# Attention values turned key-major on chip before they are stored and loaded again

## The chip, the cores and the metric

The kernel runs on one core of one Trainium2 chip. The metric is the device time of one execution in microseconds (us). Three runs of the kernel before took 553.25, 554.36 and 552.8 us, with a median of 553.25.

## The reference, cut to what matters

The input x has 128 batches of 32 rows of 256 numbers, all in float32. Four layers are added to it one after the other: a product with a matrix picked per batch, attention over a paged cache, a linear layer with an adapter picked per batch, and a second picked product with a bias. The change lies in the attention:

```
q, k, v = projections of x               # 8 query heads, 4 groups of keys and values, 32 numbers a head
q, k    = rope(rms(q)), rope(rms(k))
pos     = kv_lens[:, None] + arange(32)
blk     = block_tables at pos // 16;  off = pos % 16
k_blocks[blk, :, off, :] = k ; v_blocks[blk, :, off, :] = v
k_all, v_all = k_blocks[block_tables], v_blocks[block_tables]
scores  = q @ k_all * SCALE, allowed where pos - 128 < kpos <= pos
o       = softmax(scores) @ v_all
x       = x + o @ Wo
```

A block holds 16 keys for all 4 groups, `[group, key in block, 32]`, which is 8 KB. A batch needs at most 11 blocks (176 keys): those of its window, partly from the cache and partly newly written (merged).

## The kernel before, in words

**Front stages.** Up to about 193 us the kernel computes the first layer, the projections and the merged blocks. Its last loop normalises and rotates the queries, 16 rounds; VectorE does the products (`scale_heads` L973, `rotate_heads` L979 and L983, the sum L1058), TensorE turns the result (L686), ScalarE moves it (L1296) and SyncE stores it as `q_T` (L359). In it GpSimd also turns the merged values to group-major blocks, three copies of 128x2048 (L545), and stores them.

**Gathering.** The attention works in 4 phases (`PH`) of 32 batches (`PB`). For each phase 3 units (`u`) of 128 blocks are gathered by GpSimd with indirect DMAs (`gather_one`, L553): 128 partitions are 32 batches by 4 blocks, 8 KB each. Each unit is read twice, `n=0` from the cache (`v_orig_in`, `k_orig_in`), `n=1` from the merged blocks (`v_merged_in`, `k_merged_in`); rows that belong to the other source are skipped. Keys land in `k_raw` (`arena` 0 to 6144), values in `v_raw` (`arena` 6144 to 12288), both in the group-major order of the cache.

**Keys.** VectorE (L1091) and ScalarE (L1327) sort each unit of keys into `k_perm`, TensorE transposes them (`transpose_keys`, L740), and both move them to `kT` (L1102, L1338). These copies free `k_raw`: GpSimd waits for `k_sorted0` and `k_sorted1` at `b == 1` of a phase.

**Values.** They take a way through memory. The group-major rows are stored to `v_keys`, laid out as `[batch and group, key, 32]`, with 12 DMAs of 256 KB a phase: by GpSimd for phase 0 (L579), by SyncE for the others (`store_values`, L388). Then SyncE loads them key on partition, `vK[88 partitions, 2 chunks, 128 batch-groups, 32]`, in four parts of 8 batches (`load_values`, L394): 8 DMAs a part, 88 KB each, in runs of 128 B. There is one `v_keys` for all phases, so SyncE waits for parts 2 and 3 before it stores the next phase.

**The phase loop.** TensorE runs steps of two batches: scores of step s (L757, 16 products), transposes of the probabilities of step s-2 (L769, 8 products), pieces of the later layers (`finish`: L707, L713, L721, L728), then probabilities by values of step s-3 (L788, 16 products). At every eighth batch L788 waits for `v_part` 0 to 3, L782. VectorE shifts the scores with a mask and takes the minimum (L1119), scales the probabilities (L1141) and moves outputs (L1128); ScalarE takes the exponentials (L1351) and moves the transposed probabilities (L1361) and outputs (L1368). GpSimd makes one mask a batch (L591) into 8 buffers, so it may be 8 batches ahead of L1119 and no more. The gathers for the next phase are written out by hand between the masks:

```
for n, v0, k0 in ((0, 4, 7), (1, 11, 14)):
    if 0 <= b - v0 < 3: gather_values(n, b - v0)
    if 0 <= b - k0 < 3: gather_keys(n, b - k0)
```

VectorE and ScalarE sort the next phase's keys from step 15 on. SyncE's queue in a phase runs, in this order: values parts 2 and 3 between output stores (L372), x1 loads (L381), `load_w3` (L366), a wait for the scores of 26 batches, half of the queries (L375), `store_values`, its wait, then parts 0 and 1 for the next phase between output stores.

## Time and profile before

| | us |
|---|---|
| median of three runs | 553.25 |
| the profiled execution, its own time | 552.29 |
| its span, first to last instruction | 550.5 |
| TensorE matmul busy | 419.0 (76%) |
| TensorE weight load busy | 310.1 (56%) |
| VectorE busy | 385.9 (70%) |
| ScalarE busy | 312.3 (57%) |
| GpSimd busy | 196.5 (36%) |

The DMA queues carried 147,142 packets and 110.77 MB in the span; 115,379 of the packets were under 512 B. The mean granted TensorE clock was 0.941 of full. The times of engines overlap, so they don't add up to the span; what matters in a stage is which wait ends last there. The four phases start at about 205.7, 294.0, 376.9 and 460.9 us (the first scores, L757, of each).

### The profile page before, as it was taken

How to read it: one execution, taken by the hardware profiler on the slowest of the kernel's cores; microseconds unless marked ns; L12 is line 12 of the kernel's file. 1: busy time of each engine (PE TensorE's matmuls, PEld its weight loads, DVE VectorE, ACT ScalarE, POOL GpSimd, SP SyncE). 2: the span in 40 equal slices, each digit the busy share in tenths (PEclk: the TensorE clock that was granted, in tenths of full speed). 3: DMA queues.
4: the chain of work that ended last, by engine and by line, in shares of the span. 5: the costliest groups of instructions: out<-in, count | busy, mean ns of one | idle time of the engine just before them, and what ended most of it. 6: DMA issues, size and time to landing. Idle time of an engine off the chain costs nothing.

```text
span 550.5 us, 11869 instructions
## 1 busy us (share of the span) xinstructions
PE 419.0 (76%) x3585; PEld 310.1 (56%) x3585; DVE 385.9 (70%) x1411; ACT 312.3 (57%) x945; POOL 196.5 (36%) x302
## 2 busy tenths in 40 slices
PE   0030599764666474777999998999998999997997
PEld 0030488653454352555775775775774675775676
DVE  6688099999789946567756777756776766777732
ACT  1020244423433256577785897785896785897761
POOL 5039456665354168422007722007722031222000
PEclk9999989977779877789999999999998999999999
DMA  4699967687999899985859972759971756142011
GB/s 136 68 239 405 381 215 251 247 242 294 391 420 312 321 299 236 301 143 99 284 94 260 301 150 53 270 107 258 308 154 39 269 101 148 28 89 54 1 40 38
DMA packets 147142, 110.77 MB, mean 201 GB/s; under 512 B 115379, under 2 KB 129379, under 8 KB 141704
## 3 DMA queue, kind: packets, MB, share of 16 engines
q1 hardware_dynamic: 129408, 52.60, 37.0%
q0 software_dynamic: 11728, 52.59, 26.8%
q10 hardware_dynamic: 5944, 4.84, 3.4%
q8 instruction: 29, 0.48, 0.4%
q14 instruction: 33, 0.27, 0.2%
HBM read 93.08 MB, written 43.02 MB: 247 GB/s over the span
## 4 chain that ended last, share of the span: by engine, by line
PE 44%; DMA 20%; DVE 11%; issue 9%; ACT 8%; POOL 3%; ACTq 2%; SPq 1%; POOLq 0%; DVEq 0%
PE bank L788 9%; PE bank L769 7%; PE bank L757 7%; PE bank L707 5%; DMA arena<-block_rows 4%; PE bank L721 4%; ACT ring L1351 3%; PE bank L740 3%; DMA arena<-in_L_cond_k_blocks,slot_now 3%; PE bank L713 2%; DMA arena<-v_keys 2%; DMA arena<-merged_v,slot_now 2%; ACTq L1211 2%; DMA x_T<-ring 2%; PE bank L722 2%
## 5 line engine op out<-in xcount | busy, mean ns | idle before, releaser
L591 POOL TENSOR_TENSOR ring<-mask_wide,cols 128x176 f32<-128x176 f32 x128 | 63.3, 496 | 170.4 <-DVE ring L1119 159.0
L1351 ACT ACTIVATE ring<-ring 128x176 f32<-128x176 f32 x192 | 82.8, 433 | 66.0 <-DVE ring L1119 65.6
L1119 DVE CUSTOM_DVE_ANT_0 ring<-bank,ring 128x176 f32<-128x176 f32 x192 | 55.1, 337 | 56.9 <-PE bank L757 56.6
L1141 DVE TENSOR_SCALAR ring<-ring 128x176 f32<-128x176 f32 x256 | 80.9, 357 | 4.5
L769 PE MATMUL bank<-ident,ring 128*88 128x128 f32 x512 | 74.3, 283 | 8.2 <-ACT q_area L1361 6.8
L769 PEld LDWEIGHTS bank<-ident,ring 128*88 128x88 f32 x512 | 53.3, 126 | 28.8 <-DVE ring L1141 14.6
L757 PE MATMUL bank<-arena,qT_ph 32*64 32x176 f32 x1024 | 54.8, 329 | 5.3 <-DVE ring L1119 2.5
L646 PE MATMUL bank<-wqkv,ring 128*128 128x256 f32 x128 | 34.2, 414 | 26.2 <-ACT ring L1254 26.2
L757 PEld LDWEIGHTS bank<-arena,qT_ph 32*64 32x64 f32 x1024 | 33.4, 135 | 22.8 <-issue 11.2
L788 PE MATMUL bank<-ring,arena 88*64 88x128 f32 x512 | 36.4, 286 | 10.3 <-DMA arena<-v_keys 7.3
L525 POOL DMA_INDIRECT block_rows<-arena,row_idx x32 | 32.8, 1024 | 28.9 <-ACT arena L1241 13.4
L646 PEld LDWEIGHTS bank<-wqkv,ring 128*128 128x128 f32 x128 | 25.2, 208 | 30.8 <-ACT ring L1254 27.6
L788 PEld LDWEIGHTS bank<-ring,arena 88*64 88x64 f32 x512 | 28.4, 140 | 24.1 <-issue 16.5
L1102 DVE COPY arena<-bank 128x512 f32<-128x512 f32 (+1 forms) x24 | 15.5, 646 | 35.5 <-PE bank L740 35.5
L1361 ACT ACTIVATE q_area<-bank 88x512 f32<-88x512 f32 x64 | 37.3, 583 | 3.0 <-PE bank L769 2.3
L686 PE MATMUL bank<-ident,ring 128*128 128x128 f32 x64 | 13.2, 341 | 31.2 <-DVE ring L1058 31.2
L1361 ACT ACTIVATE ring<-bank 88x512 f32<-88x512 f32 x64 | 36.7, 581 | 0.1
L1351 ACT ACTIVATION_READ_ACCUMULATOR ring<-ring 128x1 f32 x192 | 36.2, 188 | 0.0
L788 PE MATMUL bank<-q_area,arena 88*64 88x128 f32 x512 | 35.0, 279 | 0.0
L707 PE MATMUL bank<-small,woT 128*128 128x512 f32 x56 | 28.7, 637 | 7.4 <-DVE small L1128 5.5
L788 PEld LDWEIGHTS bank<-q_area,arena 88*64 88x64 f32 x512 | 27.3, 136 | 10.9 <-issue 5.5
L1128 DVE COPY small<-bank 32x256 f32<-32x256 f32 x64 | 26.4, 412 | 8.5 <-PE bank L788 8.0
(218 smaller groups left out, 866.5 us busy)
## 6 DMA issues: line engine op xcount, KB each, us to landing
arena<-v_keys SPq DMA_DIRECT2D x128, 88.0 KB
v_keys<-arena SPq DMA_DIRECT2D x36, 256.0 KB, 4.0
block_rows<-arena POOLq DMA_DIRECT2D x3, 2048.0 KB, 8.7
arena<-block_rows POOLq DMA_DIRECT2D x3, 2048.0 KB, 13.3
x_T<-ring SPq DMA_DIRECT2D x16, 256.0 KB, 2.5
q_T<-ring SPq DMA_DIRECT2D x16, 256.0 KB, 7.0
qT_ph<-q_T SPq DMA_DIRECT2D x8, 512.0 KB, 4.3
xT_ph<-x_T SPq DMA_DIRECT2D x16, 256.0 KB, 3.4
```

The lines of the kernel that those rows point to most:

```text
L525: g.indirect_dma_start(block_rows, bass.IndirectOffsetOnAxis(ap=row_idx[:, 2 * r + i:2 * r + i + 1], axis=0), kv_o[r][:, i, :], None, boun ...
L591: g.tensor_tensor(masks[b % 8], mask_wide[:, bass.ds(at, KEYS)], cols[:, 15:16].broadcast_to([P, KEYS]), op=ALU.add).then_inc(S["mask_read ...
L646: last = mm(bank[2 + (r - 1) % 4][:, i * 256:i * 256 + 256], x1t[1 - s][:, c, i * P:i * P + P], wqkv[:, c, D:2 * D], start=c == 0, stop=c ...
L707: last = mm(bank[5 + q][:, :], woT[:, h, q * P:q * P + P], oT_ph[:, h, r0:r0 + UROWS], start=h == 0, stop=h == GSZ - 1)
L757: last = mm(bank[g // 2][64 * (g % 2):64 * (g % 2) + 64, KEYS * i:KEYS * i + KEYS], q_heads[HD * g:HD * g + HD, 64 * b:64 * b + 64], kT[HD ...
L769: last = nc.tensor.transpose(bank[2 + b % 2][0:KC, (2 * c + j) * P:(2 * c + j + 1) * P], normed[b % PR][:, j, c * KC:c * KC + KC], ident[: ...
L788: last = mm(AV_BANK[b // 4 % 2][64 * j:64 * j + 64, (b % 4) * P:(b % 4) * P + P], vK[0:KC, c, b * G + 2 * j:b * G + 2 * j + 2, :].rearrang ...
L1119: v.tensor_tensor_reduce(out=shifted[b % 4][:, j, :], in0=bank[j][:, KEYS * i:KEYS * i + KEYS], in1=masks[b % 8], scale=-1.0, scalar=3.0e3 ...
L1128: last = v.tensor_copy(*own_heads(b, g))
L1141: v.tensor_scalar(normed[b % PR][:, j, :], probs[b % PR][:, j, :], p_inv[:, 2 * b + j:2 * b + j + 1], 1.0, ALU.mult, ALU.mult).then_inc(S[ ...
L1351: s_.activation(probs[b % PR][:, j, :], shifted[b % 4][:, j, :], ACT.Exp, scale=-1.0, bias=neg_max[:, 2 * b + j:2 * b + j + 1], accum_out= ...
L1361: s_.activation(pT[b % 4][0:KC, :], bank[2 + b % 2][0:KC, :], ACT.Copy).then_inc(S["pt_moved"], 1)
```

## The change

Values are gathered, turned from group-major to key-major rows on GpSimd, one copy of 128x2048 a unit (`sort_values`), and stored by GpSimd in one DMA a unit, 128 runs of 8 KB. `v_keys` becomes `[phase, batch, key, 128]`, one area for each phase, so a key's four groups lie together and a load has runs of 512 B: 2 DMAs a part of 352 KB, in place of 8. For phase 0 values land in the old `v_raw` and are turned into `arena` 17920 on, where `vK` lies later. For phases 1 to 3 they are gathered into the area of the raw keys and turned into the old `v_raw`; only then are the keys gathered. GpSimd's order in a phase becomes: values from the cache at b = 4 to 6, merged values at 9 to 11, the three turns and stores at 14 to 16, keys from the cache at 17 to 19, merged keys at 22 to 24. SyncE stores no values and no longer waits for parts 2 and 3.

```diff
-        v_keys = dram("v_keys", [P, RSP * ROW_G])
-        v_keys_by_key = v_keys.rearrange("n (k d) -> k n d", d=HD)
-        v_keys_by_slot = v_keys.rearrange("(b g) (u q e) -> u g b q e", g=G, u=3, q=4)
+        v_keys = dram("v_keys", [PH, PB, RSP * ROW_B])
+        v_keys_by_key = v_keys.rearrange("h b (k e) -> h k b e", e=KV)
+        v_keys_by_slot = v_keys.rearrange("h b (u q e) -> h u b q e", u=3, q=4)
...
-        v_raw = arena[:, 6144:12288].rearrange("p (u e) -> p u e", u=3)
+        v_raw = [arena[:, at:at + 6144].rearrange("p (u e) -> p u e", u=3) for at in (6144, 0)]
+        v_perm = [arena[:, at:at + 6144].rearrange("p (u e) -> p u e", u=3) for at in (17920, 6144)]
...
-            def store_values(ph):
-                sp.wait_ge(S["v_merged_in"], 16 * 3 * (ph + 1))
-                for u in range(3):
-                    for g in range(G):
-                        sp.dma_start(v_keys_by_slot[u, g], v_raw[:, u, ROW_G * g:ROW_G * g + ROW_G]).then_inc(S["v_stored"], 16)
-
-            def load_values(part, lo, hi):
-                for m in range(lo, hi):
-                    n0 = 32 * part + 8 * m
-                    for c in range(2):
-                        sp.dma_start(vK[0:KC, c, n0:n0 + 8, :], v_keys_by_key[c * KC:c * KC + KC, n0:n0 + 8, :]
-                                     ).then_inc(S[f"v_part{part}"], 16)
+            def load_values(ph, part, c):
+                sp.dma_start(vK[0:KC, c, 32 * part:32 * part + 32, :].rearrange("p (b g) d -> p b (g d)", g=G),
+                             v_keys_by_key[ph, c * KC:c * KC + KC, 8 * part:8 * part + 8, :]).then_inc(S[f"v_part{part}"], 16)
...
                     load_q(ph + 1, 0)
-                    for part in (2, 3):
-                        sp.wait_ge(S[f"v_part{part}"], 16 * 8 * (ph + 1))
-                    store_values(ph + 1)
-                    sp.wait_ge(S["v_stored"], 16 * 3 * G * (ph + 1))
-                    load_values(0, 0, 2)
+                    sp.wait_ge(S["v_stored"], 16 * 3 * (ph + 2))
+                    load_values(ph + 1, 0, 0)
...
             load_q(0, 0)
-            sp.wait_ge(S["v_stored0"], 16 * 3 * G)
-            load_values(0, 0, 4)
+            sp.wait_ge(S["v_stored"], 16 * 3)
+            for c in range(2):
+                load_values(0, 0, c)
             load_q(0, 1)
-            load_values(1, 0, 4)
+            for c in range(2):
+                load_values(0, 1, c)
...
+            def sort_values(ph, u):
+                where = 1 if ph else 0
+                g.tensor_copy(v_perm[where][:, u].rearrange("p (o g d) -> p g o d", o=BLK, g=G),
+                              v_raw[where][:, u].rearrange("p (g o d) -> p g o d", g=G, o=BLK)).then_inc(S["v_sorted"], 1)
+                pool.wait_ge(S["v_sorted"], 3 * ph + u + 1)
+                pool.dma_start(v_keys_by_slot[ph, u], v_perm[where][:, u]).then_inc(S["v_stored"], 16)
...
             pool.wait_ge(S["v_merged_in"], 16 * 3)
             for u in range(3):
-                for i in range(G):
-                    pool.dma_start(v_keys_by_slot[u, i], v_raw[:, u, ROW_G * i:ROW_G * i + ROW_G]).then_inc(S["v_stored0"], 16)
+                sort_values(0, u)
...
+                        if 4 <= b < 7:
+                            gather_values(False, 0, b - 4)
+                        if b == 9:
+                            pool.wait_ge(S["v_orig_in"], 16 * 3 * (ph + 2))
+                        if 9 <= b < 12:
+                            gather_values(False, 1, b - 9)
                         if b == 14:
+                            pool.wait_ge(S["v_merged_in"], 16 * 3 * (ph + 2))
+                            pool.wait_ge(S["v_stored"], 16 * 3 * (ph + 1))
+                        if 14 <= b < 17:
+                            sort_values(ph + 1, b - 14)
+                        if 17 <= b < 20:
+                            gather_keys(0, b - 17)
+                        if b == 22:
                             pool.wait_ge(S["k_orig_in"], 16 * 3 * (ph + 2))
-                        for n, v0, k0 in ((0, 4, 7), (1, 11, 14)):
...
+                        if 22 <= b < 25:
+                            gather_keys(1, b - 22)
...
-                                pe.wait_ge(S[f"v_part{b // 8}"], 16 * 8 * (ph + 1))
+                                pe.wait_ge(S[f"v_part{b // 8}"], 16 * 2 * (ph + 1))
```

## Rows read from the trace of the kernel before

**Rows 1.** The waits, whole span: engine, line, waited for, us in total, times, longest:

```profile
POOL ring L591 <- DVE ring L1119: 159.0, 37, 20.7
PE bank L788 <- DMA arena<-v_keys: 7.3, 1, 7.3
PE bank L788 <- issue: 3.0, 1, 3.0
```

**Rows 2.** TensorE's timeline, phase 0: start, duration, operation, count, idle before it:

```profile
212.90 1.07 PE L757 MATMUL bank<-arena,qT_ph 32*64 32x176 f32 x16
...
222.41 1.98 PE L788 MATMUL bank<-ring,arena 88*64 88x128 f32 x16 [7.28 <-DMA arena<-v_keys]
...
227.36 1.09 PE L788 MATMUL bank<-q_area,arena 88*64 88x128 f32 x16
228.39 0.83 PE L757 MATMUL bank<-arena,qT_ph 32*64 32x176 f32 x16
...
235.26 0.83 PE L757 MATMUL bank<-arena,qT_ph 32*64 32x176 f32 x16
...
240.09 1.38 PE L788 MATMUL bank<-ring,arena 88*64 88x128 f32 x16 [3.00 <-issue]
...
252.34 0.83 PE L757 MATMUL bank<-arena,qT_ph 32*64 32x176 f32 x16
...
258.96 0.82 PE L757 MATMUL bank<-arena,qT_ph 32*64 32x176 f32 x16
```

**Rows 3.** SyncE's queue, the loads of value parts 0, and 1 with 2:

```profile
202.54 11.70 SPq L394 DMA_DIRECT2D arena<-v_keys  x8
...
217.79 25.22 SPq L394 DMA_DIRECT2D arena<-v_keys  x16
```

**Rows 4.** DMA queues from 202.5 to 222.5 us: packets, MB, share of 16 engines:

```profile
q0 software_dynamic: 1062, 3.06, 56.0%
q1 hardware_dynamic: 6292, 1.63, 37.9%
```

**Rows 5.** GpSimd's timeline, a turn of merged values, and the value stores:

```profile
135.09 2.04 POOL L545 COPY arena<-arena 128x2048 f32<-128x2048 f32 x1 [4.97 <-DMA arena<-block_rows]
137.43 0.56 POOL L548 DMA_DIRECT2D merged_v<-arena  x1 [0.30 <-POOL arena L545]
...
190.01 6.77 POOL L579 DMA_DIRECT2D v_keys<-arena  x12 [11.20 <-DMA arena<-merged_v,slot_now]
```

**Rows 6.** VectorE's timeline: rotation beside GpSimd's copy and alone, and the last round:

```profile
135.30 2.44 DVE L983 TENSOR_TENSOR ring<-ring,q_area 128x256 f32<-128x256 f32 x2
...
147.82 0.75 DVE L983 TENSOR_TENSOR ring<-ring,q_area 128x256 f32<-128x256 f32 x2
...
190.58 0.69 DVE L979 TENSOR_TENSOR ring<-ring,q_area 128x512 f32<-128x512 f32 x1
...
191.98 0.69 DVE L1058 TENSOR_TENSOR ring<-ring 128x512 f32<-128x512 f32 x1
```

**Rows 7.** TensorE's timeline between the queries and the scores of phase 0:

```profile
192.72 1.12 PE L686 MATMUL bank<-ident,ring 128*128 128x128 f32 x4 [2.08 <-DVE ring L1058]
...
195.47 3.87 PE L740 MATMUL bank<-ident,tables 128*128 128x128 f32 x16 [1.63 <-ACT tables L1327]
...
205.67 0.83 PE L757 MATMUL bank<-arena,qT_ph 32*64 32x176 f32 x16 [0.70 <-DVE arena L1102]
```

**Rows 8.** GpSimd's timeline, gathers for phase 1 during phase 0:

```profile
204.14 1.09 POOL L553 DMA_INDIRECT arena<-in_L_cond_v_blocks,slot_now  x1 [0.31 <-issue]
...
215.61 1.08 POOL L553 DMA_INDIRECT arena<-merged_v,slot_now  x1 [0.86 <-DVE ring L1119]
...
219.05 1.00 POOL L553 DMA_INDIRECT arena<-merged_v,slot_now  x1 [0.16 <-issue]
...
221.62 1.00 POOL L553 DMA_INDIRECT arena<-merged_k,slot_now  x1 [1.06 <-DMA arena<-in_L_cond_k_blocks,slot_now]
```

**Rows 9.** DMA issues: count, and median us from issue to landing:

```profile
arena<-merged_v,slot_now POOLq DMA_INDIRECT x12, 7.7
```

**Rows 10.** Line L1141, the scaling of probabilities: ns shortest, median, longest:

```profile
L1141 DVE TENSOR_SCALAR ring<-ring x256: 292/311/1160, 209.9 to 525.9; 128x176 f32<-128x176 f32 x128
```

**Rows 11.** Busy time of the engines in five steps of phase 1:

```profile
312.40:324.70 12.30, 12.30 (x142) 9.68 (x139) 8.30 (x42) 9.88 (x35) 3.37 (x8) 1.00 0.81 219
```

More of the change, by code:

```diff
@@ L426, in phase @@
                     if more:
[L427 removed]
+                        load_values(ph + 1, *((0, 1), (1, 0), (1, 1))[i])
                 if more:
@@ L432, in _ @@
             load_q(0, 0)
-            sp.wait_ge(S["v_stored0"], 16 * 3 * G)
-            load_values(0, 0, 4)
+            sp.wait_ge(S["v_stored"], 16 * 3)
+            for c in range(2):
+                load_values(0, 0, c)
             load_q(0, 1)
-            load_values(1, 0, 4)
+            for c in range(2):
+                load_values(0, 1, c)
             phases(phase)
@@ L557, in gather_keys, with gather_values @@
                 gather_one(k_raw[:, u].rearrange("p g o d -> p (g o d)"), (k_by_block, merged_k)[n], n, u, ("k_orig_in", "k_merged_in")[n])
-            def gather_values(n, u):
-                gather_one(v_raw[:, u], (v_by_block, merged_v)[n], n, u, ("v_orig_in", "v_merged_in")[n])
+            def gather_values(first, n, u):
+                gather_one(v_raw[0 if first else 1][:, u], (v_by_block, merged_v)[n], n, u, ("v_orig_in", "v_merged_in")[n])
+            def sort_values(ph, u):
[4 more added lines that the diff above has]
+                pool.dma_start(v_keys_by_slot[ph, u], v_perm[where][:, u]).then_inc(S["v_stored"], 16)
             g.tensor_copy(slot_now[:, :], slot_idx[:, 0, :]).then_inc(S["slots_now"], 1)
@@ L566, in _ @@
             for u in range(3):
-                gather_values(0, u)
+                gather_values(True, 0, u)
             pool.wait_ge(S["k_orig_in"], 16 * 3)
```

23 lines of the change are left out of this document (7 added, 16 removed).

## The prediction

> **What bounds the kernel now.** I read the list of waits first. TensorE is the busiest engine, and of its waits only two belong to what the change touches: L788, probabilities by values, waits 7.3 us once for the loads of the values and 3.0 us once for something that the list calls issue [rows 1]. TensorE's timeline puts both in phase 0 [rows 2]. The first, before 222.41, is batch 0, which waits for value part 0. The second, before 240.09, is the seventh step after the first: L788 there handles batch 8, and the code makes it wait for part 1, so I take it for the same cause though the row doesn't name it. In phases 1 to 3 no wait for values is listed; there the loads are hidden and making them faster gives nothing. So the whole gain lies between the scores of step 3 at 212.90 and those of step 12 at 258.96, where pieces of the later layers begin to fill TensorE.
>
> SyncE's queue shows why the values are late: the eight loads of part 0 are issued from 202.54 and land only when TensorE goes on at 222.41, and part 1 can be issued only from 217.79 [rows 3]. In these 20 us the queue of SyncE moved 6292 packets but only 1.63 MB, beside 3.06 MB of GpSimd's gathers [rows 4].
>
> **What is removed.** Without the waits, how long would steps 3 to 12 take? From 228.39 to 235.26 are two steps without a wait, 3.43 us each; the last, 252.34 to 258.96, takes 6.62 because a piece of the later layers waits for outputs there, and that stays. Eight steps of 3.43 and one of 6.62 are 34.1 us, against 46.1 now: 12.0 us less [rows 2]. It is more than 7.28 + 3.00 because TensorE runs slower after each wait: L788 took 1.98 us right after the first and 1.09 one step later.
>
> Does the new load come in time for all of this? TensorE wants part 0 at 215.13 (222.41 less 7.28), part 1 some 14 us later. The loads of part 0 shrink from 5632 runs of 128 B (8 x 88 x 8) to 1408 runs of 512 B. If SyncE's queue keeps its packets per us (6292 in 20 us, 315 per us), part 0 takes 4.5 us. If it keeps its bytes per us (82 KB), 8.8 us for 721 KB. And if this load keeps the time it has now, 19.9 us. I take 4.5 to 9, nearest to what the queue did, and keep 19.9 for a rival.
> The Trainium skill has a rule that picks between the first two (DMA: Bandwidth & Descriptors, Queues, rings and completion order): each DMA engine takes turns between its queues packet by packet, so short packets beside GpSimd's long ones lose by their number. By it part 0 takes the 4.5 us; the sum would be the same, since both are in time.
>
> When does it start? Values wait for GpSimd's three turns and stores. One turn took 2.04 us, its wait 0.30, the issue 0.56 [rows 5]: 2.9 us a unit, so the last store is issued at about 198.5, where the last of the twelve issues ended at 196.8. The twelve stores, 3 MB, were landed at 202.54, 12.5 us after the first, 0.25 MB per us. The last 1 MB at that rate lands at about 202.7; with nothing overlapped, 205. So loads start where they do now, part 0 is there at 208 to 214, and both waits go. Part 1 follows right behind it, well before its step.
>
> **What is added: GpSimd's copies beside VectorE, before phase 0.** While GpSimd turned merged values at 135.09, VectorE's pair of rotations at 135.30 took 2.44 us; the same pair takes 0.75 alone [rows 6]. So VectorE stood still until the copy ended. The new copies run at about 190.0, 192.9 and 195.8, right in VectorE's last query round (190.58 to 192.67). The first holds L979 until 192.0, 1.4 us; the second catches what is left of the round, about 2.0 us more. That round is on the path: its end releases TensorE's L686 at 192.72, then ScalarE's move and key sort, then the key transposes at 195.47 (1.63 us idle for ScalarE) and the scores at 205.67 [rows 7]. Hidden until now behind the late values, this path becomes the bound, 3.4 us later. Bounds: 1.4 if VectorE wins after the first copy, 5.3 if the third copy too holds it (the key sort is a copy on VectorE). I take 3.4.
>
> **What is added in the phases.** Each of phases 0 to 2 gets three turns, 2.9 us each with its store, plus about 0.5 for the mask of its batch: GpSimd then makes one batch in 3.3 to 3.4 us, where steps of 3.43 need one in 1.7. It has 7 batches of lead, and 159 us of its time are waits for VectorE [rows 1]; what counts is when the turns start, after the wait for the merged values at b = 14. Everything queued behind that wait, the masks of b = 15 and up, waits too, and VectorE's L1119 waits for them.
> Phase 0: cache gathers begin at 204.14 now [rows 8], 207.5 with the late keys. They land by about 217; the merged gathers are issued until about 222 (215.61 to 220.05 now), and landing took a median of 7.7 us [rows 9], less without the keys beside them: about 227. Masks of 15, 16 and 17 follow at about 230.5, 234 and 237. VectorE wants them at 230.5, 234 and 235 (step 3 at 216.3, then 3.43 a step). So about 2 us are lost, and about 1 more because copies hold L1141. I take 3, with bounds of 0 and 8.
> Phase 1 starts at 294.0. With the 20 us that phase 0 needs from its first gather, begun at about 290, merged values are there by about 310, turns end at about 320, and batch 17 is wanted at about 325 (step 8): in time. TensorE is busy all 12.30 us of the steps there, VectorE 8.30 [rows 11], so copies mostly fall in its slack: 0.5 us for phases 1 and 2 together, bounds 0 and 4.
> Keys now gathered from b = 17 to 24 are sorted at step 15; at 7 batches of lead that leaves 8 or more batches, over 20 us: nothing. SyncE's 36 stores and its waits for parts 2 and 3 were off the path: nothing. No price for the 128 B packets saved in later phases.
>
> **The sum.** The profiled execution took 552.29 us: 552.29 - 12.0 + 3.4 + 3 + 0.5 = 547.2. It stood 0.96 below the median of 553.25, so the forecast for the median is 548.2. This kernel's measurement can tell 0.3%, or 1.66 us, from no change.
>
> **Rivals.**
> *The full gain.* VectorE wins against the second copy (1.4 in place of 3.4) and merged values land early enough that no mask is late (0 to 1): 553.25 - 12.0 + 1.4 + 1 = 543.7. For it: the copy is short, and GpSimd's lead is large. Against: GpSimd's copy at 135.09 won while VectorE had work ready [rows 6]. Chance 0.18.
> *The loads stay late.* The store lands later as one 1 MB piece, or each run costs what four did, and part 0 takes 19.9 us: first wait stays, only the second goes (3.4 us), and the phase 0 loss of 3.5 is paid: about 553.3. That the runs of 512 B don't form would look the same. Against: packets per us above. Chance 0.11.
> *Slower: the copies hold VectorE in every phase.* L1141's median is 311 ns and its longest 1160 [rows 10], and the only work that GpSimd has beside it is masks of about 0.5 us: VectorE's scaling can be held as the rotations were. Nine copies in the phases, each holding it for its whole 2.0 us, are 18 us; then 553.25 - 12.0 + 3.4 + 18 = 562.6. It decides from where VectorE has less slack in a step than a copy lasts and the next scores wait for it: slower than before if more than 8.6 of the 18 reach TensorE. Against: 4 us in 12.3 are free in phases 1 and 2 [rows 11]. Late merged values in phase 0 add to it. Chance 0.13.
> The Trainium skill speaks for this rival (SBUF — State Buffer, Who interferes with whom): a copy or a scaling on VectorE can use both port pairs, and then it and GpSimd block each other for a whole instruction. By it each of the nine copies can stop VectorE fully, up to 18 us.
>
> **How the numbers follow.** Forecast 0.58, in 545 to 551.5; with the full gain that makes 0.75 for faster by over 0.3%. Loads that stay late, and a part of the losses at their bounds, give 0.12 for within 0.3%. The last rival gives 0.13 for slower. The range runs from 543.0, just under the full gain, to 554.0, which takes in the late loads and leaves most of the slower case out.
>
> **What would show it.** Right: no L788 wait at the start of phase 0, part 0 landed before TensorE asks; packets under 512 B down by 90,000; first scores 2 to 5 us after 205.67; the rotations of the last round stretched beside a GpSimd copy; a wait of L1119 for GpSimd's masks in steps 7 and 8 of phase 0; later phases as long as before, about 83 us. Wrong: a wait for v_keys that remains, or phases 1 and 2 longer by more than 2 us each, or scores at 205.7 as before.

## The result and the profile after

The changed kernel takes 561.39 us, the median of four runs (560.99 to 563.06), against 553.02 for the kernel before beside it. The ratio is 1.0177, with a 95% interval of 1.013 to 1.0223: 1.8% slower, where 0.9% faster was forecast. Its profiled execution took 563.06 us, with a span of 561.1 us; against the one of before (552.29 and 550.5) that is 10.8 us, where the medians are 8.4 apart. Of the runs below, two of the four of experiment 2, its profiled one among them, were in a slower state of the chip: its time is the middle of the other two, and its stages are rough.

The first thing to do with two spans is to cut both at the same places. A stage here runs from the first scores of a phase to those of step 12 (the first scores after the 6.6 us piece), the first stage from the start to phase 0. "Ports" is the time from VectorE's last read of a query bank (189.86 to 205.67 before) to the first scores; "late masks" is the sum of VectorE's waits for GpSimd's masks. All in us.

| kernel | first scores | ports | phase 0 | 1 | 2 | 3 | late masks | span |
|---|---|---|---|---|---|---|---|---|
| before | 205.7 | 15.8 | 53.3 | 47.8 | 49.0 | 46.8 | 0 | 550.5 |
| after | 211.3 | 20.1 | 53.7 | 47.9 | 53.1 | 47.1 | 17.5 | 561.1 |

So 5.6 us come ahead of phase 0, 4.1 in phase 2, and phase 0 looks as it did, +0.4. But that is a sum of two big numbers. Its steps 0 to 7 took 29.6 us before (205.67 to 235.26 [rows 2]) and take 21.1 now; steps 7 to 12 took 23.7 and take 32.6. The gain is there, and all of it is given back in the next five steps.

TensorE's timeline in phase 0, and one place of phase 2 (start, duration, operation, count, idle before it and what ended that):

```profile
211.30 0.82 PE L761 MATMUL bank<-arena,qT_ph 32*64 32x176 f32 x16 [0.70 <-issue]
...
221.50 1.09 PE L792 MATMUL bank<-ring,arena 88*64 88x128 f32 x16
...
232.43 0.83 PE L761 MATMUL bank<-arena,qT_ph 32*64 32x176 f32 x16
...
241.45 1.45 PE L761 MATMUL bank<-arena,qT_ph 32*64 32x176 f32 x16 [6.16 <-DVE ring L1123]
...
244.75 1.98 PE L792 MATMUL bank<-q_area,arena 88*64 88x128 f32 x16
...
248.38 1.45 PE L761 MATMUL bank<-arena,qT_ph 32*64 32x176 f32 x16 [1.66 <-DVE ring L1123]
...
264.99 0.82 PE L761 MATMUL bank<-arena,qT_ph 32*64 32x176 f32 x16
...
431.03 3.78 PE L711 MATMUL bank<-small,woT 128*128 128x512 f32 x4 [4.81 <-DVE small L1132]
```

L792 (L788 before) has no wait for values left, at 221.50 or after it; the two waits of [rows 2] are gone. In their place stands one of 6.16 us for VectorE, and behind it TensorE runs slower: L792 takes 1.98 us at 244.75 against 1.09 at 221.50. The granted clock of these stretches says the same, 1.00 (the level of 2.4 GHz) ahead of the stall and 0.50 (1.2 GHz) behind it (stretch, length, busy time and instructions of each engine, granted clock, DMA share, GB/s):

```profile
228.35:232.43 4.08, 3.02 (x42) 2.12 (x40) 3.66 (x20) 4.01 (x15) 0.43 (x1) 1.00 1.06 295
...
241.45:248.38 6.93, 5.27 (x41) 3.81 (x41) 3.18 (x17) 2.90 (x11) 5.36 (x7) 0.50 0.86 346
```

What VectorE waited for is in its own timeline:

```profile
192.57 2.44 DVE L987 TENSOR_TENSOR ring<-ring,q_area 128x256 f32<-128x256 f32 x2
195.05 2.72 DVE L1062 TENSOR_TENSOR ring<-ring 128x512 f32<-128x512 f32 x1
197.69 2.84 DVE L1095 COPY tables<-arena 128x1024 f32<-128x1024 f32 x1
...
240.69 0.34 DVE L1123 CUSTOM_DVE_ANT_0 q_area<-bank,ring 128x176 f32<-128x176 f32 x1 [6.75 <-POOL ring L591]
...
247.71 0.34 DVE L1123 CUSTOM_DVE_ANT_0 ring<-bank,ring 128x176 f32<-128x176 f32 x1 [2.88 <-POOL ring L591]
...
429.61 0.34 DVE L1123 CUSTOM_DVE_ANT_0 q_area<-bank,ring 128x176 f32<-128x176 f32 x1 [4.24 <-POOL ring L591]
```

The first three lines are the last query round and the key sort beside GpSimd's three copies: 2.44, 2.72 and 2.84 us where the same operations take 0.75 and 0.69 alone [rows 6], and the copy took 0.75 before (at 192.59). The last three are the masks. GpSimd's timeline says why they were not there:

```profile
212.46 1.00 POOL L547 DMA_INDIRECT arena<-in_L_cond_v_blocks,slot_now  x1 [0.16 <-issue]
213.47 1.35 POOL L591 TENSOR_TENSOR ring<-mask_wide,cols 128x176 f32<-128x176 f32 x3
222.98 0.99 POOL L547 DMA_INDIRECT arena<-merged_v,slot_now  x1 [8.16 <-DMA arena<-in_L_cond_v_blocks,slot_now]
...
226.41 0.99 POOL L547 DMA_INDIRECT arena<-merged_v,slot_now  x1 [0.16 <-issue]
227.43 1.35 POOL L591 TENSOR_TENSOR ring<-mask_wide,cols 128x176 f32<-128x176 f32 x3
237.32 1.89 POOL L558 COPY arena<-arena 128x2048 f32<-128x2048 f32 x1 [8.55 <-DMA arena<-merged_v,slot_now]
239.51 0.59 POOL L561 DMA_DIRECT2D v_keys<-arena  x1 [0.30 <-POOL arena L558]
240.19 0.47 POOL L591 TENSOR_TENSOR ring<-mask_wide,cols 128x176 f32<-128x176 f32 x1
240.61 1.88 POOL L558 COPY arena<-arena 128x2048 f32<-128x2048 f32 x1
...
428.07 0.99 POOL L547 DMA_INDIRECT arena<-merged_k,slot_now  x1 [6.60 <-DMA arena<-in_L_cond_k_blocks,slot_now]
```

Between 213.5 and 240.2 GpSimd waits twice in its queue, 8.16 us for the cache values and 8.55 us for the merged ones, and every mask behind the second wait waits with it. The first masks that follow come 3.4 us apart (240.19, 243.62), as each has a copy and a store ahead of it. At 428.07 it is the same with the keys: the wait at b = 22 ends 8.0 us after the last gather that it waits for (its issue ended at 420.02), and the mask comes too late for VectorE at 429.61.

The list of waits adds it up (engine, line, waited for, us in total, times, longest):

```profile
POOL ring L591 <- DVE ring L1123: 91.5, 17, 16.3
POOL arena L558 <- DMA arena<-merged_v,slot_now: 31.2, 4, 11.1
POOL arena L547 <- DMA arena<-in_L_cond_k_blocks,slot_now: 19.9, 3, 9.5
DVE q_area L1123 <- POOL ring L591: 14.6, 5, 6.8
POOL arena L547 <- DMA arena<-in_L_cond_v_blocks,slot_now: 14.3, 2, 8.2
DVE ring L1123 <- POOL ring L591: 2.9, 1, 2.9
```

The slack that looked so large, 159.0 us of GpSimd waiting for VectorE [rows 1], has shrunk to 91.5 (some of either can be waits for transfers that the list puts down to VectorE, as experiment 4 shows), and for the first time VectorE waits for GpSimd: 14.6 and 2.9 us. The short packets went as the change says, from 115,379 under 512 B to 23,635; the page's count of packets and its row of the scaling:

```profile
DMA packets 74085, 110.75 MB, mean 197 GB/s; under 512 B 23635, under 2 KB 60163, under 8 KB 67112
...
L1145 DVE TENSOR_SCALAR ring<-ring 128x176 f32<-128x176 f32 x256 | 85.7, 376 | 4.6
```

### The profile page after: what moved, and what is told of

The parts are those of the page before. It is cut to its first block, busy times and chain, and to the rows that moved or that the text cites. A ratio compares the mean times of both kernels' runs of the same rounds, so it can differ in the third digit from the quotient of the medians.

```text
span 561.1 us, 11749 instructions
## 1 busy us (share of the span) xinstructions
PE 425.1 (76%) x3585; PEld 313.9 (56%) x3585; DVE 397.1 (71%) x1411; ACT 312.4 (56%) x945; POOL 218.5 (39%) x314
## 2 busy tenths in 40 slices
DMA packets 74085, 110.75 MB, mean 197 GB/s; under 512 B 23635, under 2 KB 60163, under 8 KB 67112
## 4 chain that ended last, share of the span: by engine, by line
PE 45%; DMA 18%; DVE 17%; issue 8%; ACT 4%; POOL 3%; ACTq 2%; POOLq 1%; DVEq 0%
PE bank L792 8%; PE bank L773 7%; PE bank L761 7%; PE bank L711 5%; PE bank L744 4%; DMA arena<-block_rows 4%; PE bank L725 4%; DMA x_T<-ring 3%; DMA arena<-in_L_cond_k_blocks,slot_now 3%; DVE ring L987 3%; ACTq L1215 2%; DVE ring L977 2%; PE bank L717 2%; DMA arena<-merged_v,slot_now 2%; PE bank L726 2%
## 5 line engine op out<-in xcount | busy, mean ns | idle before, releaser
L591 POOL TENSOR_TENSOR ring<-mask_wide,cols 128x176 f32<-128x176 f32 x128 | 61.4, 492 | 104.0 <-DVE ring L1123 91.5
L1145 DVE TENSOR_SCALAR ring<-ring 128x176 f32<-128x176 f32 x256 | 85.7, 376 | 4.6
L761 PE MATMUL bank<-arena,qT_ph 32*64 32x176 f32 x1024 | 56.4, 337 | 13.1 <-DVE ring L1123 10.3
L650 PE MATMUL bank<-wqkv,ring 128*128 128x256 f32 x128 | 35.5, 427 | 26.5 <-ACT ring L1258 26.5
L761 PEld LDWEIGHTS bank<-arena,qT_ph 32*64 32x64 f32 x1024 | 34.1, 138 | 31.1 <-issue 17.8
L711 PE MATMUL bank<-small,woT 128*128 128x512 f32 x56 | 29.1, 645 | 11.5 <-DVE small L1132 9.6
L792 PE MATMUL bank<-q_area,arena 88*64 88x128 f32 x512 | 36.5, 287 | 0.0
L792 PE MATMUL bank<-ring,arena 88*64 88x128 f32 x512 | 36.2, 285 | 0.0
L792 PEld LDWEIGHTS bank<-ring,arena 88*64 88x64 f32 x512 | 28.4, 141 | 13.9 <-issue 7.1
L558 POOL COPY arena<-arena 128x2048 f32<-128x2048 f32 x12 | 23.1, 1929 | 31.2 <-DMA arena<-merged_v,slot_now 31.2
L792 PEld LDWEIGHTS bank<-q_area,arena 88*64 88x64 f32 x512 | 28.6, 141 | 11.2 <-issue 5.9
```

Source lines behind the costliest of these rows:

```text
L558: g.tensor_copy(v_perm[where][:, u].rearrange("p (o g d) -> p g o d", o=BLK, g=G), v_raw[where][:, u].rearrange("p (g o d) -> p g o d", g= ...
L591: g.tensor_tensor(masks[b % 8], mask_wide[:, bass.ds(at, KEYS)], cols[:, 15:16].broadcast_to([P, KEYS]), op=ALU.add).then_inc(S["mask_read ...
L650: last = mm(bank[2 + (r - 1) % 4][:, i * 256:i * 256 + 256], x1t[1 - s][:, c, i * P:i * P + P], wqkv[:, c, D:2 * D], start=c == 0, stop=c ...
L711: last = mm(bank[5 + q][:, :], woT[:, h, q * P:q * P + P], oT_ph[:, h, r0:r0 + UROWS], start=h == 0, stop=h == GSZ - 1)
L761: last = mm(bank[g // 2][64 * (g % 2):64 * (g % 2) + 64, KEYS * i:KEYS * i + KEYS], q_heads[HD * g:HD * g + HD, 64 * b:64 * b + 64], kT[HD ...
L792: last = mm(AV_BANK[b // 4 % 2][64 * j:64 * j + 64, (b % 4) * P:(b % 4) * P + P], vK[0:KC, c, b * G + 2 * j:b * G + 2 * j + 2, :].rearrang ...
```

## The experiments

The theory after reading the trace had three parts. The values were late because the keys' gathers ran beside their loads, and the new order, not the longer runs, removed the waits. The time lost again is that of masks held back behind GpSimd's waits. And the copies ahead of phase 0 cost 4 to 6 us by holding VectorE. The rivals: short runs were the cause; the copies slow VectorE everywhere. All kernels are in one table at the end of this section. The runs came in three groups (experiments 1 to 3, 4 to 6, 7 to 9), each with its own runs of the kernel before (551.45, 553.74 and 552.72 us); the ratios are to these.

**1. No late masks, in the changed kernel and in the one before.** VectorE's shift reads a fixed mask and doesn't wait for GpSimd, which still makes its masks. Left out: the mask of each batch, so the probabilities are those of other keys.

```
-  dve.wait_ge(S["mask_ready"], ph * PB + b + 1)
-      in1=masks[b % 8], ...
+      in1=mask_wide[:, 0:KEYS], ...
```

> The changed kernel, but VectorE's L1123 reads one fixed mask from mask_wide and does not wait for GpSimd's masks, which are still made, at the same pace; attention outputs are those of a wrong mask. Theory (late masks): GpSimd's waits for the gathers at b = 9, 14 and 22 hold the masks back; the profile shows 14.6 + 2.9 us of L1123 waiting for L591, and TensorE cold after it, so without the wait the time falls from 561 to 545 to 549 us, below the kernel before. Rival (held ports): the copies stop VectorE; then it stays at 558 or more, since the copies are all still there.

> The kernel before with the same edit, a control: it leaves out the real masks and VectorE's wait for them, nothing else. Late masks: nothing waits for masks in that profile, so 552 to 554 us, no change. If the edit itself saves time (a shorter wait chain on VectorE), it shows here, and is taken off the result of the first run.

Measured: the changed kernel falls to 545.17 us (ratio to before 0.988, 0.9805 to 0.9955), 16 us less, as expected. The kernel before, with the same edit, stays at 551.83 (1.0005, 0.9971 to 1.004), and its waits for values stay, 5.84 and 2.70 us. So the late masks cost the changed kernel 16 us, more than the whole loss. With both kernels free of them the change is worth 6.7 us by the medians and 5.4 by the spans: 8.1 in phase 0 and 2.4 in the later ones, less 5.0 at the first scores (212.57 against 207.58).

**2. The first turns only after the key sort.** One wait on GpSimd, for VectorE's first two key sorts, ahead of the three turns of phase 0.

```
+ pool.wait_ge(S["k_sorted1"], 2)
  for u in range(3):
      sort_values(0, u)
```

> The changed kernel, with GpSimd waiting for VectorE's first two key sorts before it turns the values of phase 0. Theory (held ports ahead of phase 0): the last query round is no longer held, the first scores come 3 to 4 us earlier, at about 207.5; value part 0 lands at about 213, still ahead of its products; 557 to 559 us. Rival: the values become late again as the copies end 4 us later, the first L792 waits for them, and the time stays at 561.

Measured: 557.36 and 562.31 us, 559.8 in the middle (1.0165, 1.0072 to 1.0258): between the theory's 557 to 559 and the rival's 561, and not told apart from the changed kernel. Most of the port cost is gone (16.9 us from the last bank read to the first scores, 20.1 in the changed kernel), and no product of values waits for its loads, so the rival's reason is not the one. The late masks are 20.3 us here and phase 0 takes 58.0: by this one rough profile, what is won ahead of phase 0 is lost in it.

**3. Runs of 128 B again.** The turned values are loaded in eight loads a part with the runs of before; turns and order as changed.

```
+ for g in range(G):
+     sp.dma_start(vK[0:KC, c, 32 * part + g:32 * part + 32:G, :],
+                  v_keys_by_key[ph, c * KC:c * KC + KC, 8 * part:8 * part + 8, HD * g:HD * g + HD]
+                  ).then_inc(S[f"v_part{part}"], 16)
```

> The changed kernel, but each value part is loaded by 8 DMAs of 88 KB in runs of 128 B, as before, from the new rows. Theory (the number of packets makes values late): the first L792 waits 4 to 8 us and the wait for part 1 returns; but masks are late anyway, so much of this hides behind them: 561 to 565 us. Rival (the keys' gathers moved out of the way are what made part 0 early): part 0 lands in time and the steps 0 to 7 of phase 0 last 21 us as they do with runs of 512 B.

Measured: 561.15 us (1.019, 1.0104 to 1.0277), the time of the changed kernel, and no wait for values: steps 0 to 7 of phase 0 take 21.4 us. The theory's time came, but by the rival's way. Short runs alone did not make the values late. (TensorE asks for part 0 16.2 us after its first load is issued here, 207.31 to 223.52, and asked after 12.6 in the kernel before; experiment 7 is the stricter test.) But GpSimd's timeline shows what the long ones do:

```profile
214.63 1.00 POOL L549 DMA_INDIRECT arena<-in_L_cond_v_blocks,slot_now  x1 [0.16 <-issue]
222.29 1.00 POOL L549 DMA_INDIRECT arena<-merged_v,slot_now  x1 [5.29 <-DMA arena<-in_L_cond_v_blocks,slot_now]
...
225.72 0.99 POOL L549 DMA_INDIRECT arena<-merged_v,slot_now  x1 [0.16 <-issue]
234.64 1.89 POOL L560 COPY arena<-arena 128x2048 f32<-128x2048 f32 x1 [6.54 <-DMA arena<-merged_v,slot_now]
```

Cache values are there 6.7 us after the end of the last issue (215.63 to 222.29) against 9.5 in the changed kernel (213.46 to 222.98), merged ones 7.9 us (226.71 to 234.64) against 9.9 (227.40 to 237.32). The first difference holds in every kernel of this study with the new order and its wait at b = 9 or 12: 6.7 us here and in experiment 4 and 7.1 in experiment 8, with runs of 128 B, against 8.8 to 9.8 with runs of 512 B. So loads of 512 B runs, in flight at the same time, slow the gathers of the cache values by 2 to 3 us. The second does not hold so well: in experiment 4 merged values took 9.5 us with runs of 128 B. The Trainium skill (DMA: Bandwidth & Descriptors, Queues, rings and completion order) has each DMA engine take turns between its queues packet by packet. If longer runs make longer packets, SyncE's queue takes more of each round; for the cache values the traces agree in direction, but no run tests the turns themselves. The late masks are 13.0 us here, 17.5 in the changed kernel, and the time is the same.

**4. The order of the gathers alone.** The kernel before with nothing but the new positions in GpSimd's stream: no copies, stores and loads as they were.

```
- if b == 11: pool.wait_ge(S["v_orig_in"], ...)
- if b == 14: pool.wait_ge(S["k_orig_in"], ...)
- for n, v0, k0 in ((0, 4, 7), (1, 11, 14)):
+ if b == 9:  pool.wait_ge(S["v_orig_in"], ...)
+ if b == 14: pool.wait_ge(S["v_merged_in"], ...)
+ if b == 22: pool.wait_ge(S["k_orig_in"], ...)
+ for n, v0, k0 in ((0, 4, 17), (1, 9, 22)):
```

> The kernel before, with only the order of GpSimd's gathers changed to the new one (values at b = 4 and 9, keys at 17 and 22, with the waits at 9, 14 and 22); no copies, old stores and loads. Late masks: the waits alone hold masks back; L1119 waits for L591 for 4 us or more, most of it in phase 2 at b = 22; the gathers beside the first loads are fewer, so the two waits for values shrink; 550 to 556 us. Rival (it takes the copies): no wait of L1119 for masks at all, 546 to 550 us.

Measured: 543.89 us (0.9821, 0.9767 to 0.9875), four runs within 0.7 us, the lowest median of this study and below what either side expected (550 to 556, rival 546 to 550). The rival's sign came: hardly a wait for masks. GpSimd's timeline, and the one line of VectorE that waited for a mask:

```profile
218.26 0.99 POOL L553 DMA_INDIRECT arena<-merged_v,slot_now  x1 [5.37 <-DVE ring L1121]
...
222.64 1.37 POOL L591 TENSOR_TENSOR ring<-mask_wide,cols 128x176 f32<-128x176 f32 x3
232.05 0.47 POOL L591 TENSOR_TENSOR ring<-mask_wide,cols 128x176 f32<-128x176 f32 x1 [8.04 <-DVE ring L1121]
...
234.49 1.07 POOL L553 DMA_INDIRECT arena<-in_L_cond_k_blocks,slot_now  x1 [0.29 <-issue]
```

```profile
232.55 0.34 DVE L1121 CUSTOM_DVE_ANT_0 q_area<-bank,ring 128x176 f32<-128x176 f32 x1 [0.41 <-POOL ring L591]
```

The same three waits stand in GpSimd's stream, and they last: 5.37 us before 218.26 and 8.04 before 232.05. The list names VectorE for both, but by the code the first issue waits for the cache values alone, and the mask at 232.05, that of batch 15, needs VectorE's work on batch 7, done by 219; so I take both for the transfers. GpSimd's lead is used up here too: VectorE asks for that mask at 232.14 and waits 0.41 us, all that it waits for masks in the whole run. Counted from the first scores, VectorE asks for mask 15 after 23.5 us and it is begun after 23.4; in the changed kernel it asks after 22.6, and the mask is begun after 28.9, as GpSimd's wait ends 2.6 us later and a turn of 2.9 us stands ahead of it. The order alone is barely in time. No wait for values is left, with 128 B runs. Two windows, steps 0 to 7 and 7 to 12 of phase 0, this kernel first, then the changed one (stretch, length, busy time and instructions of each engine, granted clock, DMA share, GB/s):

```profile
208.67:230.64 21.97, 17.89 (x216) 12.68 (x217) 18.16 (x94) 17.82 (x67) 9.20 (x14) 0.84 0.89 215
230.64:253.02 22.38, 17.77 (x207) 12.85 (x205) 17.32 (x77) 17.60 (x60) 13.23 (x22) 0.92 0.85 179
```

```profile
211.30:232.43 21.13, 17.51 (x216) 12.21 (x216) 16.14 (x94) 17.64 (x67) 8.72 (x14) 0.84 0.97 234
232.43:264.99 32.56, 22.87 (x207) 16.27 (x205) 17.71 (x76) 17.82 (x60) 21.05 (x29) 0.69 0.75 238
```

In the second window 207 matmuls cost TensorE 17.77 us in the one and 22.87 in the other, at a mean granted clock of 0.92 and 0.69. Of the 10.2 us between the two windows 5.1 are slower matmuls, the rest idle time. VectorE's waits for masks in the changed kernel's window are 6.75, 2.88 and 0.88 us, 10.5 together: that list told the cost well, and half of it shows on TensorE as slower matmuls and not as idle time.

**5. No copies in the phases.** In phases 0 to 2 each turn copies 32 columns instead of 2048. Left out: the turning of those phases' values.

```
- g.tensor_copy(v_perm[where][:, u]..., v_raw[where][:, u]...)
+ g.tensor_copy(v_perm[1][:, u, 0:32], v_raw[1][:, u, 0:32])
```

> The changed kernel, but in the phases each turn copies only 32 columns of its unit; the stores and all waits stay. The values of phases 1 to 3 are wrong. Late masks: the wait for the gathers at b = 14 stays and the three masks behind it come 1.7 us apart, not 3.5: the mask waits fall from 17.5 us to about 8, the time to 555 to 558. Rival (held ports): the time falls by the nine copies' share, below 553.

Measured: 555.26 us (1.0028, 0.9995 to 1.0061), 6 us less than the changed kernel, as expected. (The profiled execution was the fastest of ten, 551.73 us, so its span is 3.5 below the others' middle.) Phases 1 and 2 take 46.8 us each, so their stalls need the copies. Phase 0 keeps most of its own: late masks of 9.8 and 0.6 us, nearly all there, as GpSimd's wait for the merged values is no shorter than in the changed kernel:

```profile
236.88 0.21 POOL L562 COPY arena<-arena 128x32 f32<-128x32 f32 x1 [10.01 <-DMA arena<-merged_v,slot_now]
```

So in phase 0 the wait costs more than the copies behind it.

**6. Turns in the old order of gathers.** Values are turned from b = 20 in six half units through the key sort's buffers, gathers stay at b = 4, 7, 11 and 14 as before, loads in 512 B runs. A second kernel adds the wait of experiment 2.

```
  for n, v0, k0 in ((0, 4, 7), (1, 11, 14)): ...
+ if b == TURN_AT: pool.wait_ge(S["v_merged_in"], 16 * 3 * (ph + 2))
+ if TURN_AT <= b < TURN_AT + 6: turn_half(ph + 1, b - TURN_AT)
```

> A version that keeps the old order and places of the gathers (values at b = 4 and 11, keys at 7 and 14) and turns the values from b = 20 on, six half units through the key sort's buffers, which are free then. Right results. Late masks: no mask is late, the two waits for values stay away unless the keys' gathers beside the loads bring them back; the 3.6 us ahead of phase 0 stay: 545 to 549 us. Rival (held ports): the nine units of copies cost as much here, 556 or more.

> The version with the old order, and GpSimd waits for VectorE's first two key sorts before it turns the values of phase 0: 541 to 546 us, 3 to 4 below the version without the wait, if values are still in time; the same as it if they become late again.

Measured: 546.57 us (0.9861, 0.9806 to 0.9916) and 546.58 (0.9868, 0.9809 to 0.9927). The first kernel has no wait for values, and with the wait at b = 20 its late masks are 1.6 us. Its keys' gathers begin late, 9.0 us after the loads of part 0 (216.21 against 207.23). The gated kernel is the stricter test: keys follow after 6.5 us, as they did before (6.8), TensorE asks for part 0 9.7 us after its first load (209.57 to 219.23), and it is there. So with 512 B runs part 0 comes in time beside the keys' gathers, and either half of the change removes the first wait. In the second kernel the 3.8 us won at the ports (16.9 against 20.7) come back as a wait of 3.26 us at batch 8, which by the code waits for part 1; so the time is that of the first kernel and not the 541 to 546 us that were hoped for, and for part 1 long runs beside the keys are only just in time. TensorE's timeline:

```profile
235.15 1.97 PE L804 MATMUL bank<-ring,arena 88*64 88x128 f32 x16 [3.26 <-issue]
```

**7. Only the keys later.** The kernel before with values at b = 4 and 11 as they were, and the keys at 17 and 22.

```
- if b == 14: pool.wait_ge(S["k_orig_in"], ...)
- for n, v0, k0 in ((0, 4, 7), (1, 11, 14)):
+ if b == 22: pool.wait_ge(S["k_orig_in"], ...)
+ for n, v0, k0 in ((0, 4, 17), (1, 11, 22)):
```

> The kernel before with the order of the gathers changed in one point: the values' gathers stay at batches 4 and 11, the keys' cache gathers move to batch 17 and their merged ones to batch 22, waits at 11 and 22. No copies, stores and loads as before. If the values were late only because the keys' gathers shared the transfers with them, the values arrive in time here too: no wait for the value loads, step 0 to step 7 of phase 0 at 21 to 23 us as where the whole order was changed (it was 29.6), 543 to 546 us in all. If the other points of that order mattered (the merged values' wait earlier, at batch 9), the wait for the values stays in part and the time is 548 to 552.

Measured: 546.4 us (0.9893, 0.9834 to 0.9952). The first wait is gone, steps 0 to 7 take 21.6 us; the second stayed, against the expectation. The loads of part 0 in SyncE's queue; TensorE's first product of values, and the one that waits; the keys' first gather in GpSimd's timeline:

```profile
204.48 7.79 SPq L394 DMA_DIRECT2D arena<-v_keys  x8
```

```profile
217.13 1.09 PE L788 MATMUL bank<-ring,arena 88*64 88x128 f32 x16
...
235.03 1.97 PE L788 MATMUL bank<-ring,arena 88*64 88x128 f32 x16 [4.98 <-issue]
```

```profile
223.26 1.00 POOL L553 DMA_INDIRECT arena<-in_L_cond_k_blocks,slot_now  x1 [0.16 <-DVE ring L1119]
```

With 128 B runs and no gathers of keys beside them, part 0 was there 12.7 us after its first load was issued (204.48 to 217.13), which is when TensorE asked in the kernel before too; there it took 19.9 us.

b = 17 is no moment but a place in a queue. GpSimd runs 7 batches ahead, so it issued the keys at 223.26, while part 1 of the values was loading (the loads were issued from 215.78). In experiment 4 the wait for merged values at b = 14 held the queue until 232.05, and the keys followed three batches later, at 234.49. The nearer the keys' gathers come to the loads, the more the values are late: two waits with keys from 209.30 on (before), one of 5.0 us at 223, none at 234.

**8. Copies for nothing.** The kernel of experiment 4 with GpSimd's three copies ahead of phase 0, into an area that nobody reads.

```
  for u in range(3):
+     g.tensor_copy(arena[:, 17920 + 2048 * u:19968 + 2048 * u]..., v_raw[:, u]...)
+     pool.wait_ge(S["v_turned"], u + 1)
      ...
```

> The kernel before in the changed order of gathers alone (543.9 us), with three GpSimd copies of 128 x 2048 into an area that nobody reads, ahead of phase 0's stores; results unchanged. If what the turns cost ahead of phase 0 is the port that they hold against VectorE's rotation, masks and key sort, the first scores come 3.5 to 6 us later after the first store than the 15.7 of before, and the whole takes 547 to 550 us. If the copies lie beside other work (the rival), the first scores keep their distance of 15.9 us and the whole stays at 543.5 to 545.

Measured: 546.96 us (0.9888, 0.983 to 0.9946), 3.1 above experiment 4 by the medians, at the low end of the 547 to 550 expected. The four runs spread from 543.64 to 548.6, so the time alone does not rule out the rival's 545; the trace does, as the path to the first scores did grow. VectorE's timeline:

```profile
192.38 2.44 DVE L988 TENSOR_TENSOR ring<-ring,q_area 128x256 f32<-128x256 f32 x2
194.86 0.69 DVE L1063 TENSOR_TENSOR ring<-ring 128x512 f32<-128x512 f32 x1
...
202.51 1.74 DVE L1096 COPY tables<-arena 128x1024 f32<-128x1024 f32 x1
```

With four stores between two copies VectorE meets two of them (1.7 and 1.1 us lost), and the time from last bank read to first scores is 17.9 us, not 20.1 or more. In the changed kernel the copies follow each other after 2.8 us, and the work that one lets go runs into the next. The path to the first scores was expected to grow by 3.5 to 6 us and grew by 2.6 against experiment 4, less than that; another 3.0 went in phase 0, where TensorE waits 3.2 us for values, since these stores and with them the loads are issued later (208.96 against 205.88). Work ahead of both was 2.3 us faster in this execution, for no reason that the kernels show.

**9. The waits later in the queue.** The changed kernel with its turns, and GpSimd's waits at later batches.

```
- if b == 9: pool.wait_ge(S["v_orig_in"], ...)
- if 9 <= b < 12: gather_values(False, 1, b - 9)
- if b == 14: ...
- if 14 <= b < 17: sort_values(ph + 1, b - 14)
- if 17 <= b < 20: gather_keys(0, b - 17)
- if b == 22: pool.wait_ge(S["k_orig_in"], ...)
- if 22 <= b < 25: gather_keys(1, b - 22)
+ if b == 12: pool.wait_ge(S["v_orig_in"], ...)
+ if 12 <= b < 15: gather_values(False, 1, b - 12)
+ if b == 19: ...
+ if 19 <= b < 22: sort_values(ph + 1, b - 19)
+ if 22 <= b < 25: gather_keys(0, b - 22)
+ if b == 27: pool.wait_ge(S["k_orig_in"], ...)
+ if 27 <= b < 30: gather_keys(1, b - 27)
```

> The changed kernel, turns in place, with GpSimd's waits later in its batches: the wait for the merged values and their gathers at batch 12 (was 9), the wait for the values and the turns at 19 to 21 (was 14 to 16), the cache keys' gathers at 22 to 24, the wait for them and the merged keys' gathers at 27 to 29 (was 22). If the time is lost because GpSimd waits in its queue with few masks in hand, VectorE's wait for masks falls from 17.5 us to under 6 and the time to 548 to 553. If the rival holds (the later keys are then late for the key sort of the next phase, or the copies' cost is what is left), TensorE or VectorE waits for the keys at the phase's end and the time stays at 557 to 562.

Measured: 549.23 us (0.9929, 0.9895 to 0.9962), 12 us less than the changed kernel, as expected, with copies, stores and loads the same. VectorE's list of waits:

```profile
DVE q_area L1123 <- POOL ring L591: 1.2, 1, 1.2
DVE ring L1123 <- POOL ring L591: 1.0, 1, 1.0
```

The late masks fall from 17.5 to 2.2 us and phase 0 takes 42.4 us, the shortest of all. No wait for the keys appears at the phases' ends. What it lacks against experiment 4 is mainly the 5.0 us at the ports, and 2.3 us in phase 2. There TensorE runs slower behind a short idle stretch: L711 takes 3.22 us at 416.62, after 1.84 us of idle time, where the same piece takes 1.95 in experiment 4 (at 413.81, after 1.51). The kernel before has the same in its phase 2 (3.40 us at 421.30, stage 49.0), so it is no effect of the late masks; why it comes in some kernels and not in others stays open.

| kernel | median us | ports | phase 0 | 1 | 2 | 3 | late masks | span |
|---|---|---|---|---|---|---|---|---|
| 1, changed, free masks | 545.2 | 21.5 | 43.6 | 46.8 | 46.8 | 47.1 | 0 | 545.0 |
| 1, before, free masks | 551.8 | 16.3 | 51.7 | 47.3 | 47.0 | 48.8 | 0 | 550.4 |
| 2, turns after key sort | 559.8 | 16.9 | 58.0 | 52.0 | 52.5 | 47.1 | 20.3 | 564.9 |
| 3, runs of 128 B | 561.2 | 21.4 | 50.2 | 50.9 | 49.7 | 47.1 | 13.0 | 559.1 |
| 4, order alone | 543.9 | 15.4 | 44.3 | 46.8 | 46.8 | 47.1 | 0.4 | 541.7 |
| 5, no copies in phases | 555.3 | 20.9 | 51.3 | 46.8 | 46.8 | 47.1 | 10.4 | 549.7 |
| 6, turns, old order | 546.6 | 20.7 | 43.1 | 47.4 | 47.0 | 47.1 | 1.6 | 546.0 |
| 6, the same, gated | 546.6 | 16.9 | 46.6 | 47.2 | 47.7 | 47.2 | 1.4 | 545.6 |
| 7, only keys later | 546.4 | 16.0 | 47.5 | 47.3 | 47.1 | 46.8 | 1.0 | 543.3 |
| 8, copies for nothing | 547.0 | 17.9 | 47.4 | 46.8 | 46.8 | 47.1 | 0 | 545.0 |
| 9, waits later | 549.2 | 20.3 | 42.4 | 47.4 | 49.1 | 47.1 | 2.2 | 546.2 |

## Why the prediction was wrong, step by step

**The step that failed: "So about 2 us are lost, and about 1 more"**, the late masks of phase 0, with its follower for phases 1 and 2. Forecast 3 and 0.5 us, bounds 8 and 4; measured in phase 0 are 8.9 us more in steps 7 to 12 than before, 10.2 more than in experiment 4, and in phases 1 and 2 4.2 more than before (in phase 2 6.2 more than in experiment 4, as the kernel before has a slower stretch of its own there). The mechanism was named rightly, masks queued behind the wait at b = 14. Four sizes in it were wrong.
- Landing times. Merged values were put at 227, "less without the keys beside them"; GpSimd's wait ended at 237.3. Cache values were put at 217; that wait ended at 223.0. The gathers began 1.5 us later than forecast (208.97), and without the keys the loads of 512 B took their place beside the gathers (2 to 3 us on the cache values, experiment 3). The first of the late masks was forecast at 230.5 and came at 240.2.
- The price of a late mask. About 2 us of waits were counted, where VectorE waits 10.5 us in these steps. TensorE's slower stretch behind them, 5.1 of the 10.2 us between the windows of experiment 4, has no place in the forecast, which had just used that effect for the gain (1.98 against 1.09 us).
- Keys at b = 22 got the price "nothing", since their sort is far off. Their consumer was not late; the masks queued behind their wait were, 4.24 us in phase 2.
- Phases 1 and 2 were declared in time from the start times alone. In phase 2 GpSimd's lead is used up by waits of 6.2 and 5.9 us for the values, three batches with turns, and 6.6 us for the keys; phase 1, whose turns began at 319.2 where they were forecast to end at about 320, still loses only 0.1 us.

**Both value waits go**: right, but the 12.0 us were too many. With no late mask in the way, phase 0 shrinks from 53.3 to 43.6 us (experiment 1, with 51.7 for its control), 44.3 (experiment 4) and 43.1 (experiment 6): 8 to 10 us. The forecast's own stretch, steps 3 to 12, took 46.1 and takes 35.6, 37.0 and 35.1 there, against 34.1. The 3.43 us a step were taken from two steps; in experiment 4 the eight steps from 216.07 to 246.40 average 3.79.

**Why the values were late**: the prediction gave the number of short packets as the cause, and so saw no worth in the new order. Experiments 3, 4 and 7 show part 0 in time with 128 B runs once the keys' gathers are elsewhere, and the gated kernel of experiment 6 shows 512 B runs of part 0 in time beside them. From the first issue to the landing, part 0 took 19.9 us with 128 B beside the keys (202.54 to 222.41), 13.5 without them (experiment 8), and at most 9.7 with 512 B beside them. So packets per us was the better guess for long runs, but the number of packets was not the only cause. That what was short was the loads' share of the transfers next to the gathers is my reading of these figures; no run shows the share itself.

**Copies ahead of phase 0**: forecast 3.4 us, bounds 1.4 and 5.3. Measured 4.3 in the changed kernel (20.1 less 15.8), and 4.5 to 5.7 in the other kernels with three copies in a row; all three copies held VectorE, the third in the key sort, which was the upper bound's case, at 1 us less than that bound. The first scores came 5.6 us later, where 2 to 5 were named as the sign; 1.4 of it was there before the copies began (191.23 against 189.86), which is no effect of the change that I can name: that moment lies between 188.4 and 193.3 in the kernels of this study, whose front stages are alike.

**The slower rival** gave 562.6 us, close to the 561.4 measured, but by another mechanism: nine copies that hold VectorE for 18 us. The scaling's mean rose from 357 to 376 ns, 256 x 19 = 4.9 us of VectorE's time and not 18; and with all copies in place experiment 9 is faster than the kernel before. Its sentence that late merged values in phase 0 add to it was the real case; it was priced only in the main sum, at 3 us.

**The sum.** -8.5 (steps 0 to 7 of phase 0), +8.9 (steps 7 to 12), +4.3 (ports), +1.4 (ahead of them), +4.2 (phases 1 and 2), +0.3 (phase 3) are 10.6 us, the difference of the spans. Forecast for the same terms: -12.0, +3, +3.4, 0, +0.5, 0. The first two are net: the forecast's -12.0 spans steps 3 to 12, so a part of the gain lies hidden in the +8.9. Taken against experiment 4, whose phase 0 has the gain and no late masks, they are -8.9 and +9.3. So the spans miss the forecast by 15.7 us: 3.1 of gain that was not there, 6.3 of late masks in phase 0, 3.7 in phases 1 and 2, 0.9 at the ports, 1.4 ahead of them and 0.3 in phase 3. The medians miss it by 2.4 less, as the profiled execution was the slowest of its four.

Still open: what share of the late masks belongs to the copies and what to the loads of 512 B. Taking away either leaves 10 to 13 us of the 17.5, taking away both leaves 0.4, and later waits with both leave 2.2, so they are not terms of a sum. That each only counts when the lead is already gone is argued from this, not shown by itself.

## What to carry to other kernels

When an in-order engine feeds a ring of buffers and also waits for transfers, price each wait for everything behind it: put the end of the wait, not its place in the code, against the lead in us that the ring gives, and count TensorE's slower stretch afterwards together with its idle time. A transfer that comes late is late against what flies beside it, so try the order of the issues alone before rebuilding the layout: here it gave 1.8% with a few batch numbers changed, and with 0.4 us of a late mask it was at the edge of what the lead allows. Moving an item to a later batch of a queue that runs ahead moves it only if something holds the queue.

## What the runs showed of the hardware

- The size of the runs on one queue changes the other's landing: with loads in 512 B runs the three gathers of cache values were there 8.8 to 9.8 us after their last issue in five kernels, with 128 B runs 6.7 to 7.1 in three. The merged values took 9.9 and 7.9 us in the changed kernel and experiment 3, but 9.5 with 128 B runs in experiment 4.
- GpSimd copies of 128 x 2048 that follow each other after 2.8 us stretched VectorE's 0.69 to 0.75 us operations to 2.44, 2.72 and 2.84 us, also a sum of two inputs (L1062); spaced by 4.4 to 5.0 us they held two of them. The Trainium skill (SBUF — State Buffer, Who interferes with whom) says that a copy in a two-port mode and GpSimd lock each other out for a whole instruction, and that an operation with two SBUF inputs contends with GpSimd's reads; the trace agrees, as the three each ended 0.6 us after a copy of GpSimd did (at 194.40, 197.21 and 199.96).
- After TensorE's wait of 6.16 us its 16 products of L792 took 1.98 us instead of 1.09, and the granted clock stood at 0.50, the level of 1.2 GHz, from 241.45 to 253.53, where it had been 1.00 from 228.35 to 232.43; over the five steps its mean was 0.69.
